# Start of an adapter-and-experts kernel: other load order and queues, a warm-up on zeros, one register load ahead of a wait

## The diff under test

The first A part is one chunk instead of two (64 KB) and the second three chunks; both are issued by ScalarE, ahead of the gate weights and the ids, which were first on that queue. SyncE's queue so begins with the first W chunk (256 KB). The third A part stays on SyncE, behind W part 2. The warm-up is seven products instead of five; their operand is the first 128 columns of `M_now[0]`, set to zero by VectorE's first instruction, and no longer the identity. TensorE waits for the identity later, in front of the first transposes. In the staging for v = 8, ScalarE's wait for the last PSUM copies stands behind the load of the adapter number into a register, and no longer ahead of it.

```diff
-WARM_UP = 5
+WARM_UP = 7
-A_PARTS = ((0, 2), (2, 4), (4, 8))
+A_PARTS = ((0, 1), (1, 4), (4, 8))
...
         @block.sync
...
-            load_A_part(0)
             load_W_part(0, 0, 0, 0, 1)
             load_W_part(1, 0, 0, 1, 2)
-            load_A_part(1)
             load_W_part(2, 0, 0, 2, HALF)
-            load_A_part(2)
+            load_A_part(sp, 2)
             load_W_part(3, 0, 1, 0, 2)
             load_W_part(4, 0, 1, 2, HALF)
...
         @block.scalar
         def _(act):
+            load_A_part(act, 0)
+            load_A_part(act, 1)
             act.dma_start(gate_sb[:], gate_dram).then_inc(gate_landed, DMA)
...
                 a = act.value_load(ids_sb[0:1, b:b + 1], min_val=0, max_val=NA - 1)
+                if v == NB:
+                    act.wait_ge(odd_rows, STEPS)
+                    act.wait_ge(even_rows, STEPS)
...
             last.then_inc(odd_rows, 1)
-            act.wait_ge(odd_rows, STEPS)
-            act.wait_ge(even_rows, STEPS)
             for v in range(NB, 2 * NB):
                 stage_M(v)
...
         @block.vector
...
+            nc.vector.memset(M_now[0][:, 0:P], 0.0).then_inc(warm_zeros, 1)
             for n in range(len(A_PARTS)):
                 dve.wait_ge(A_landed[n], DMA)
...
         @block.tensor
...
             def Bx_transposes(b):
                 q = b % 2
+                pe.wait_ge(consts_made, 1)
                 pe.wait_ge(BxT_copied, b + 1)
...
             def warm(products):
                 for _ in range(products):
-                    nc.tensor.matmul(ps_X[0][:, 0:P], ident[:], ident[:], start=True, stop=True)
+                    nc.tensor.matmul(ps_X[0][:, 0:P], M_now[0][:, 0:P], M_now[0][:, 0:P], start=True, stop=True)
...
-            pe.wait_ge(consts_made, 1)
+            pe.wait_ge(warm_zeros, 1)
             warm(WARM_UP)
```

More of the change, by code:

```diff
@@ L107, in adaln_ffn @@
         zeroed = sem("zeroed")
+        warm_zeros = sem("warm_zeros")
         gate_widened = sem("gate_widened")
@@ L164, in store, with load_A_part @@
             engine.dma_start(out_dram[:, b, chunks, :], x_keep[:, b, chunks, :]).then_inc(stored[blk], DMA)
+        def load_A_part(engine, n):
+            begin, end = A_PARTS[n]
+            engine.dma_start(A_T[0][:, begin:end, :], A_dram[:, begin:end, :]).then_inc(A_landed[n], DMA)
         @block.sync
@@ L177, in load_W_part @@
                              W_dram[0, step, :, half * HALF + begin:half * HALF + end, :]).then_inc(W_first[n], DMA)
-            def load_A_part(n):
-                begin, end = A_PARTS[n]
-                sp.dma_start(A_T[0][:, begin:end, :], A_dram[:, begin:end, :]).then_inc(A_landed[n], DMA)
-            load_A_part(0)
             load_W_part(0, 0, 0, 0, 1)
             load_W_part(1, 0, 0, 1, 2)
-            load_A_part(1)
             load_W_part(2, 0, 0, 2, HALF)
-            load_A_part(2)
+            load_A_part(sp, 2)
             load_W_part(3, 0, 1, 0, 2)
```

## What the kernel has to compute

```python
# x (8,256,1024), A (8,1024,16), B (8,16,1024), gate_w (1024,8), expert_w W (8,1024,1024), float32
Bx     = einsum('bni,bri->bnr', x, B[ids])
h      = einsum('bnr,bor->bno', Bx, A[ids])          # rank 16 per batch
logits = einsum('bsh,he->bse', h, gate_w)
w_e    = softmax of the top 2 logits, spread on 8 experts
out    = x + einsum('bseo,bse->bso', einsum('bsh,eho->bseo', h, W), w_e)
```

## The kernel as it stood

| what | before |
|---|---|
| median of 3 runs (lowest to highest) | 165.19 us (165.11 to 166.47) |
| profiled execution: own time, span | 166.24 us, 164.1 us |
| TensorE busy | 157.2 us, 96% of the span |
| VectorE, ScalarE, GpSimd busy | 92.4, 57.0, 4.2 us |
| chain that ended last | TensorE 91%, VectorE 3%, DMA 3% |
| line 506, the steps' matmuls | 117.1 us, 256 of 606 ns |
| granted TensorE clock, mean | 0.999 |
| DMA rate in the first five slices of 4.1 us | 106, 318, 430, 413, 427 GB/s |

### Profiler output for the unedited kernel

One profiled execution on the slowest core, in us unless ns is written; L12 is line 12 of the kernel. 1 busy time (PEld: TensorE's weight loads), 2 busy tenths in 40 slices (PEclk: granted clock), 3 DMA queues, 4 the chain that ended last, 5 costly groups with the idle time before them and its releaser, 6 DMA issues.

```text
span 164.1 us, 1817 instructions
## 1 busy us (share of the span) xinstructions
PE 157.2 (96%) x572; PEld 81.9 (50%) x572; DVE 92.4 (56%) x262; ACT 57.0 (35%) x109; POOL 4.2 (3%) x21
## 2 busy tenths in 40 slices
PE   6699999999999999999999999999999999989991
PEld 5244434434353544444443555464646464778880
DVE  0030051516867786777777694795308830699772
ACT  3000001906070615152433434268007572655300
POOL 4000100000000000000000000000000000000000
PEclk9999999999999999999999999999999999999999
DMA  4899999999999999999999999794110303009986
GB/s 106 318 430 413 427 425 416 418 416 427 421 419 421 421 421 415 425 415 429 421 417 417 419 427 393 222 391 194 60 68 0 132 0 128 0 38 403 388 323 256
DMA packets 9816, 52.05 MB, mean 317 GB/s; under 512 B 1352, under 2 KB 1872, under 8 KB 4944
## 3 DMA queue, kind: packets, MB, share of 16 engines
q1 hardware_dynamic: 8208, 47.19, 71.1%
q10 hardware_dynamic: 1600, 4.76, 7.3%
HBM read 43.55 MB, written 8.39 MB: 317 GB/s over the span
## 4 chain that ended last, share of the span: by engine, by line
PE 91%; DVE 3%; DMA 3%; issue 0%; ACT 0%; ACTq 0%; SPq 0%; DVEq 0%
PE ps_P L506 70%; PE ps_X L566 7%; PE ps_B L519 5%; PE ps_P L566 4%; DMA W_sb<-W_dram 3%; PE ps_B L566 2%; DVE M_sb L146 2%; PE ps_B L528 1%; PE ps_B L536 1%; DVE M_sb L141 1%; DVE x_keep L446 0%; ACT M_now L279 0%; PE ps_X L578 0%; ACTq L276 0%; SPq L181 0%
## 5 line engine op out<-in xcount | busy, mean ns | idle before, releaser
L506 PE MATMUL ps_P<-W_sb,A_T 128*128 128x512 f32 x256 | 117.1, 606 | 1.4 <-DMA W_sb<-W_dram 1.4
L506 PEld LDWEIGHTS ps_P<-W_sb,A_T 128*128 128x128 f32 x256 | 47.9, 193 | 56.4 <-issue 55.6
L141 DVE COPY M_sb<-ps_P 32x512 f32<-32x512 f32 x30 | 20.6, 686 | 31.0 <-PE ps_P L506 30.7
L141 ACT COPY M_sb<-ps_P 32x512 f32<-32x512 f32 x34 | 19.6, 577 | 22.9 <-PE ps_P L506 17.4
L146 DVE COPY M_sb<-ps_P 16x512 f32<-16x512 f32 x32 | 22.0, 686 | 5.9 <-ACT M_sb L141 5.3
L146 ACT COPY M_sb<-ps_P 16x512 f32<-16x512 f32 x32 | 18.5, 577 | 2.0 <-DVE x_keep L446 1.6
L566 PE MATMUL ps_X<-GT,M_now 128*128 128x256 f32 x64 | 15.2, 381 | 0.0
L446 DVE TENSOR_TENSOR x_keep<-x_keep,ps_X 128x512 f32<-128x512 f32 x16 | 10.7, 685 | 6.6 <-PE ps_X L566 6.5
L566 PEld LDWEIGHTS ps_X<-GT,M_now 128*128 128x128 f32 x64 | 12.1, 190 | 3.7 <-issue 2.1
L264 ACT COPY BxT<-ps_B 128x256 f32<-128x256 f32 x8 | 3.0, 372 | 29.9 <-PE ps_B L519 29.9
L279 ACT COPY M_now<-M_sb 128x512 f32 x16 | 9.7, 617 | 6.7 <-PE ps_P L566 2.8
(11 more groups left out here) (47 smaller groups left out, 55.9 us busy)
## 6 DMA issues: line engine op xcount, KB each, us to landing
W_sb<-W_dram SPq DMA_DIRECT2D x30, 1024.0 KB, 20.1
x_keep<-x_dram SPq DMA_DIRECT2D x8, 1024.0 KB, 25.0
out_dram<-x_keep ACTq DMA_DIRECT2D x8, 512.0 KB, 2.8
out_dram<-x_keep SPq DMA_DIRECT2D x7, 512.0 KB, 2.9
W_sb<-W_dram SPq DMA_DIRECT2D x3, 512.0 KB, 6.7
W_sb<-W_dram SPq DMA_DIRECT2D x2, 256.0 KB, 4.4
BT_sb<-B_cols_dram SPq DMA_DIRECT2D x1, 512.0 KB, 11.9
AG_all<-AG_rows_dram ACTq DMA_DIRECT2D x1, 512.0 KB, 9.0
```

The source lines that it names most:

```text
L141: return copy(M_sb[Q * i:Q * i + Q, blk * NA + 2 * j + odd_adapter, :], ps_P[Q * j:Q * j + Q, n, :])
L506: ins = nc.tensor.matmul(ps_P[:, n, :], A_T[step % 2][:, kk, :], W_sb[slot][:, k, :], start=(kk == 0), stop=(kk == K - 1))
```

## Measured

Run time went down by 0.53%.

| what | before | after |
|---|---|---|
| median of 13 runs each, side by side | 166.06 us | 165.23 us |
| ratio after to before, 95% interval | | 0.9947 (0.9926 to 0.9968) |
| profiled execution: own time, span | 166.24 us, 164.1 us | 165.24 us, 163.3 us |
| first product of step 0 starts | 5.42 us | 4.36 us |
| step 0 ends | 14.82 us | 14.57 us |

What follows compares the result with a forecast made beforehand. The prediction took TensorE, 91% of the chain, to bound the kernel. Its terms, 0.5 + 2.0 + 0.45 = 2.95 us, gave 162.3 us, range 161.4 to 164.3 us.

Steps and rivals of the forecast that it cites:

- Start: Before step 0: first W chunk issued some 0.45 us sooner with less A data beside it; first product at about 4.9 us, 0.5 us.
- Pace: Step 0: zeros warm-up brings the faster pace near the first product; 2.5 us lost, 0.5 us given back, 2.0 us gained.
- the allowance of 0.5 us for the DMA: Step 0: 0.5 us given back because the DMA, at 410 to 430 GB/s, delivers the remaining 2 MB hardly ahead of TensorE.
- End: Staging for v = 8: register load ahead of the wait, copy some 0.6 us sooner; TensorE's 0.47 us gap counts, 0.45 us.
- cost nothing: Queue order at the start: later gate weights and ids are needed only from about 10 us on, so no loss was counted.

## Afterwards

### Why the prediction was wrong

The direction was right and the size was not: 162.3 us was forecast (165.19 - 2.95 is 162.24), with a range of 161.4 to 164.3 us, and 165.23 us was measured, a gain of 0.8 us (166.06 to 165.23 us) where 2.95 us was expected. The sum had three terms. Step 0 is the first of the 16 steps of matmuls, 16 instructions whose W data come in five transfers.

- **Start, forecast 0.5 us: too small.** The prediction put the first W chunk at the head of its queue and counted the earlier issue and less A data beside it. The first product starts 1.06 us sooner (4.36 instead of 5.42 us). What it left out: the ids load, 128 reads of the same 32 bytes, no longer runs beside the first W chunk. With that load moved to near 23 us in the kernel before, and nothing else changed, the first product came at 4.86 us, 0.56 us sooner, about half of the gain. These are single traces; with the old load order unchanged the first product came anywhere from 5.42 to 5.91 us.
- **Pace, forecast 2.0 us: the step that failed.** Step 0 took 9.40 us where a later step takes 6.87 us; the prediction laid the 2.5 us to a half pace of TensorE after idling, and gave back 0.5 us for the DMA. The first half held. TensorE reaches its fast pace at about 7.2 us instead of about 10.0 us: 0.43 instead of 0.85 us from one weight load to the next. Of the eight traces, in the four where TensorE idled for 0.29 us or less between warm-up and first product (the new queues with the old warm-up among them) the fast pace came by 7.2 us, and in the four where it idled for 0.84 to 1.82 us not before 8.9 us; with the new warm-up alone it idled for 1.50 us and had the fast pace at about 9.2 us. That it is the gap, and not the earlier first product that came with it each time, is argued and not shown. The Trainium skill, "TensorE: Matmul & The Clock Gate", part 1, gives the array two clock levels, 1.2 GHz after idling and 2.4 GHz when busy; the factor of two in the spacing agrees. What failed is the allowance of 0.5 us for the DMA, reckoned with 410 to 430 GB/s throughout, though from 4.1 to 8.2 us the kernel before had moved only 318 GB/s, and with the moved ids load put at nothing. Step 0 did not shrink from 9.40 us to some 7.4 us, it grew to 10.21 us (4.36 to 14.57), because TensorE now waits for data, 1.47 us of it in one piece for the fourth W transfer.
- **End, forecast 0.45 us: right.** The load of the adapter number into a register moved ahead of a wait, and the pause of TensorE behind it closed. From the end of step 0 to the last product it is 144.34 us after the change and 144.91 us before, 0.57 us less, in the change and with the register load moved alone.

So 1.06 - 0.81 + 0.57 = 0.82 us by the two traces, and 0.83 us by the medians. That they agree to 0.01 us is luck: in three traces with the old load order the end of step 0 alone varied from 14.49 to 14.82 us.

**The main cause** of the small gain is the ids load. It asks for the same 32 bytes 128 times, and while it ran the DMA moved 204 and 279 GB/s from 7 to 9 us instead of some 420. The change moved it from the time before the first product into the middle of step 0, where the fourth W transfer is on its way: that transfer landed at 10.77 us. With the ids laid out in 128 rows of DRAM, so that each packet reads bytes of its own and nothing else differs, the DMA moved 429 and 410 GB/s there, the fourth W transfer landed at 9.25 us, step 0 ended at 13.06 instead of 14.57 us, and the kernel took 163.86 us, a ratio to the kernel before of 0.9855 (0.9813 to 0.9896) against 0.9947 (0.9926 to 0.9968) for the change alone. With the ids load issued near 22 us instead, step 0 ended at 13.23 us.

That is 1.5 us of the missing 2.1 us. The rest is mainly the term's own size: without the ids' stall step 0 still takes 8.55 us (4.51 to 13.06), 1.7 us over the 6.87 us of a later step, where 0.5 us had been allowed. About 0.5 us of it is the first product, still at the slow pace (0.96 us from its start to the next one's); most of the rest is waiting for the third W transfer until 7.27 us and for the fourth until 9.39 us. In that run the DMA moved only 204 to 276 GB/s from 2 to 5 us, ahead of any ids report (the first came at 7.56 us); the reason was not tried and stays open.

The statement that the gate weights and ids "cost nothing" because they are needed only from 10 us on looked at their use alone. They were not waited for in a way that mattered; what the ids cost was paid by the transfer that ran beside them.

### What to carry to other kernels

When a load is moved, ask what its packets do to the transfers that it will now run beside, not only when its own data are needed: 4 KB cost 1.5 us here. In the first microseconds of this kernel a row that every partition needs was better laid out once for each partition in DRAM than read 128 times from one place; near 26 us the same 128 reads left the DMA at 361 GB/s or more, so it is worth trying where a transfer that something waits for is on its way, and not a rule. And a warm-up is worth what the first product's data allow: while TensorE ran at half pace it hid how late the data came, and the faster pace turned that into a wait.

### What the runs showed of the hardware

- With 128 packets that read the same 32 bytes under way the DMA moved 204 and 279 GB/s from 7 to 9 us, and 221 and 250 GB/s with the new queues alone; with 128 packets of 32 bytes from separate rows at the same place it moved 429 and 410 GB/s. Between 22 and 30 us the same repeated reads left it at 361 GB/s or more in every microsecond.
- A delay of the slowest shares stays. In the changed kernel two of the sixteen reports of the W transfer that landed at 10.77 us came 0.7 and 0.9 us behind the others, and in the transfer that landed at 28.19 us, 17 us on, the last two were still 0.5 us behind the next.
- The granted clock reads 1.00 in every stretch of 1 us from the start, also where the weight loads follow each other at 0.85 us, twice the later 0.43 us. That column is no evidence there: the trace's first clock record, at full clock, begins only at 7.15 us in the changed kernel and at 10.04 us in the kernel before, just where the spacing of the weight loads falls, and what lies ahead of the first record is shown as 1.00. In the other six traces the first record begins between 5.40 and 10.52 us, each time where that spacing falls.
